# GpSimd writes the normalised tokens; eight tiles transposed by TensorE, eight by the crossbar, with the loads of x on SyncE's queue

**Trace summary.** How to read it: one execution, slowest core, us unless ns; L and a number is a source line. 1 busy time by engine, 2 the same in 40 slices (tenths; PEclk the granted TensorE clock), 3 DMA queues, 4 the chain that set the end, 5 groups by cost and what they waited for, 6 DMA issues and landing times.

```text
span 768.6 us, 9721 instructions; the slowest of 8 cores (760.3 to 768.6 us)
## 1 busy us (share of the span) xinstructions
PE 735.7 (96%) x3904; PEld 384.2 (50%) x3904; DVE 253.7 (33%) x310; ACT 133.9 (17%) x231; POOL 18.9 (2%) x39
## 2 busy tenths in 40 slices
PE   1679999999999999999999999999999999999997
PEld 1467865465466644444444444444444444444443
DVE  5754411011012211272116411461137211641156
ACT  4576701401400011101110011101110111001100
POOL 2100000000000000000000000000000000000000
PEclk9898999999999999999999999999999999999999
DMA  6699600000050092043005300412013300000037
GB/s 189 136 188 153 106 2 1 1 1 0 1 110 1 1 166 54 15 95 55 1 0 110 56 1 0 96 25 46 0 30 80 56 1 1 1 0 1 1 140 298
DMA packets 32620, 42.60 MB, mean 55 GB/s; under 512 B 26160, under 2 KB 26160, under 8 KB 30272
## 3 DMA queue, kind: packets, MB, share of 16 engines
q0 software_dynamic: 4928, 27.30, 17.4%
q1 hardware_dynamic: 27648, 14.68, 8.8%
HBM read 46.17 MB, written 8.39 MB: 71 GB/s over the span
## 4 chain that ended last, share of the span: by engine, by line
PE 93%; DMA 3%; issue 2%; DVE 1%; ACT 1%; SPq 0%; DVEq 0%; ACTq 0%; POOLq 0%
PE ps L393 22%; PE ps L370 22%; PE ps L356 22%; PE ps L305 13%; PE ps L333 5%; PE ps L331 5%; PE ps L329 5%; DMA xnT<-xntok 2%; DMA x_sb<-x 1%; PE ps L286 1%; DVE xntok L524 1%; PE ps L276 0%; DVE st_bn L507 0%; DVE x_sb L602 0%; SPq L225 0%
## 5 line engine op out<-in xcount | busy, mean ns | idle before, releaser
L370 PE MATMUL ps<-xnT,pT_gu 128*128 128x512 bf16 x768 | 173.6, 379 | 0.0
L356 PE MATMUL ps<-xnT,pT_gu 128*128 128x512 bf16 x768 | 173.6, 379 | 0.0
L393 PE MATMUL ps<-ex_hd 128*128 128x512 bf16 x768 | 166.7, 379 | 0.0
L596 DVE TENSOR_TENSOR ex_hd<-scr,ps 128x1024 bf16<-128x1024 f32 x48 | 58.6, 1222 | 279.9 <-ACT scr L497 279.9
L305 PE MATMUL ps<-pT_gu,xnT 128*128 128x256 bf16 (+1 forms) x768 | 119.3, 320 | 12.5 <-DMA xnT<-xntok 10.8
L602 DVE SCALAR_TENSOR_TENSOR x_sb<-ps,x_sb 128x1024 f32<-128x1024 f32 x96 | 117.0, 1223 | 41.9 <-PE ps L393 41.9
L497 ACT ACTIVATE scr<-ps 128x1024 f32<-128x1024 f32 x48 | 49.1, 1023 | 413.5 <-PE ps L370 413.4
L370 PEld LDWEIGHTS ps<-xnT,pT_gu 128*128 128x128 bf16 x768 | 75.2, 98 | 90.6
L393 PEld LDWEIGHTS ps<-ex_hd 128*128 128x128 bf16 x768 | 75.1, 98 | 90.6
L356 PEld LDWEIGHTS ps<-xnT,pT_gu 128*128 128x128 bf16 x768 | 75.1, 98 | 90.5
L305 PEld LDWEIGHTS ps<-pT_gu,xnT 128*128 128x128 bf16 x768 | 77.9, 102 | 52.7 <-issue 13.7
(11 more groups left out here) (32 smaller groups left out, 117.3 us busy)
## 6 DMA issues: line engine op xcount, KB each, us to landing
x_sb<-x POOLq DMA_DIRECT2D x16, 512.0 KB, 6.3
o<-x_sb SPq DMA_DIRECT2D x16, 512.0 KB, 2.7
pT_gu<-wg POOLq DMA_DIRECT2D x6, 1024.0 KB, 8.5
pT_gu<-wu POOLq DMA_DIRECT2D x6, 1024.0 KB, 13.1
ex_hd<-wd POOLq DMA_DIRECT2D x6, 1024.0 KB, 8.0
xnT<-xntok SPq DMA_TRANSPOSE x12, 5.2
pT_gu<-ptile SPq DMA_TRANSPOSE x12, 4.7
sb_id<-ident POOLq DMA_DIRECT2D x1, 32.0 KB, 4.4
```

What stands on the lines that cost most here:

```text
L356: te.matmul(gate[:, q * 512:(q + 1) * 512], wg_sl(b, dc, hcb), xnT_sl(dc, th * 1024 + q * 512, 512), start=(dc == 0), stop=(dc == NDC - 1))
L370: ins = te.matmul(up[:, q * 512:(q + 1) * 512], wu_sl(b, dc, hcb), xnT_sl(dc, th * 1024 + q * 512, 512), start=(dc == 0), stop=(dc == NDC ...
L393: ins = te.matmul(out[:, q * 512:(q + 1) * 512], hact_sl(hcb, tt * 128, 128), wd_sl(b, hcb, q * 512, 512), start=(hcb == 0), stop=(hcb == ...
L596: v.tensor_tensor(out=hact_sl(hcb, th * 1024, 1024), in0=e32_sl(idx), in1=unit2((2 * idx + 1) % 4), op=ALU.mult).then_inc(s_hact, 1)
```

**Timings so far.**

| | us |
|---|---|
| median of 3 runs | 771.05 (769.85 to 772.16) |
| profiled execution | 770.28 |
| its span, slowest core (spans of the cores: 760.3 to 768.6) | 768.6 |
| TensorE matmul busy | 735.7 (96%) |
| VectorE busy | 253.7 (33%) |
| ScalarE busy | 133.9 (17%) |
| GpSimd busy | 18.9 (2%) |

**Reference program.**

```python
xn = _layernorm(x)                       # per core: x is 2048 x 1024, fp32
# attention branch
logp = log_softmax(xn); p = exp(logp)
cross = einsum('bid,bjd->bij', p, logp)
kl = sum(p * logp)[:, :, None] - cross
attn = softmax(-kl);  out_a = einsum('bij,bjd->bid', attn, xn)
# feed-forward branch (integer weights times 1/127, HIDDEN = 3072)
h = silu(xn @ wg.T) * (xn @ wu.T);  out_f = h @ wd.T
return x + out_a + out_f
```

**Patch.** GpSimd writes the xn tokens (x times 1/std plus the negated mean/std) in place of VectorE (which subtracted the mean and multiplied). All loads of x go to SyncE's queue at the start, with no waits; that of tile 0 is split in two halves, each with its own semaphore. EARLY goes from 4 to 8. The score units of query tiles 0 to 7 are listed anew: ten quarters (a quarter is 128 keys by one query tile) at a step, with four query tiles in one unit where all four are ready. In TensorE's order the transposes of p stand ahead of those of xn, with units ahead of, between and behind them; ScalarE evacuates the xn transposes of a tile one step later.

```diff
-EARLY = 4
-AHEAD = 4
+EARLY = 8
+QUARTERS = 10
...
-    todo = [(j, t0, 2) for t0 in (0, 2, 4, 6) for j in range(NT)]
-    at = {}
-    for k in range(NT + 1):
-        ready = [u for u in todo if u[1] + 1 <= k - 2 and u[0] <= k - 1]
-        at[k] = ready[:UNITS_PER_TILE]
-        todo = [u for u in todo if u not in at[k]]
-    at[NT + 1] = todo
+    done, at = set(), {}
+    for k in range(NT + 2):
+        at[k], quarters = [], 0
+        room = QUARTERS if k <= NT else 8 * NT
+        for t0 in (0, 4):
+            for j in range(max(k - 1, 0) if k <= NT else NT):
+                halves = [(j, t, 2) for t in (t0, t0 + 2)
+                          if (j, t) not in done and t + 1 <= k - 2]
+                if len(halves) == 2:
+                    halves = [(j, t0, 4)]
+                for u in halves:
+                    if quarters + u[2] <= room:
+                        at[k].append(u)
+                        quarters += u[2]
+                        done.update((j, t) for t in range(u[1], u[1] + u[2], 2))
     return at
...
+def new_tiles(n):
+    old = set(t for _j, t0, nt in UNITS[:n] for t in range(t0, t0 + nt))
+    _j, t0, nt = UNITS[n]
+    return [t for t in range(t0, t0 + nt) if t not in old]
...
         @block.sync
         def _(sy):
+            for h in range(2):
+                c = slice(h * 512, h * 512 + 512)
+                sy.dma_start(out=xs(0)[:, c],
+                             in_=x_r[:, 0, c]).then_inc(s_x0[h], 16)
+            for t in range(1, NT):
+                sy.dma_start(out=xs(t), in_=x_r[:, t, :]).then_inc(s_x[t], 16)
             for k in range(EARLY, NT + 1):
...
         @block.gpsimd
         def _(g):
-            g.dma_start(out=xs(0), in_=x_r[:, 0, :]).then_inc(s_x[0], 16)
             g.dma_start(out=sb_id[:, :], in_=id_hbm[:, :]).then_inc(s_id, 16)
-            for t in range(1, NT):
-                if t >= AHEAD:
-                    g.wait_ge(s_mv, t - AHEAD + 1)
-                g.dma_start(out=xs(t), in_=x_r[:, t, :]).then_inc(s_x[t], 16)
+            for t in range(NT):
+                g.wait_ge(s_nmr, t + 1)
+                g.tensor_scalar(
+                    out=xtok_sl(t, 0, D), in0=xs(t),
+                    scalar1=st_rstd[:, t:t + 1], scalar2=st_nmr[:, t:t + 1],
+                    op0=ALU.mult, op1=ALU.add).then_inc(s_xnc, 1)
...
-            for k in sorted(UNITS_AT):
+            for k in range(NT + 2):
                 units = len(UNITS_AT[k])
-                for _u in range(units // 2):
+                before = units // 2
+                between = (units - before) // 2
+                for _u in range(before):
+                    score(n)
+                    n += 1
+                if 1 <= k <= EARLY:
+                    transp_p(k - 1)
+                for _u in range(between):
                     score(n)
                     n += 1
                 if k < EARLY:
                     transp_xn(k)
-                if 1 <= k <= EARLY:
-                    transp_p(k - 1)
-                for _u in range(units - units // 2):
+                for _u in range(units - before - between):
                     score(n)
                     n += 1
...
         ScalarE, for k in range(NT + 3):
+                if 1 <= k <= EARLY:
+                    evac_xnT(k - 1)
                 if k < NT:
                     exp_tile(k)
...
-                if k < EARLY:
-                    evac_xnT(k)
...
         VectorE, stats(t) and the loop over the tiles:
-                v.wait_ge(s_x[t], 16)
+                v.wait_ge(s_x[t] if t else s_x0[0], 16)
...
+                if t == 0:
+                    v.wait_ge(s_x0[1], 16)
...
                     neg_mean_rstd(k)
-                    xn_tok(k)
```

More of the change, by code:

```diff
@@ L28 @@
 EPS = 1e-5
-EARLY = 4
-AHEAD = 4
+EARLY = 8
+QUARTERS = 10
 def score_units():
-    todo = [(j, t0, 2) for t0 in (0, 2, 4, 6) for j in range(NT)]
-    at = {}
-    for k in range(NT + 1):
-        ready = [u for u in todo if u[1] + 1 <= k - 2 and u[0] <= k - 1]
-        at[k] = ready[:UNITS_PER_TILE]
-        todo = [u for u in todo if u not in at[k]]
-    at[NT + 1] = todo
+    done, at = set(), {}
[13 more added lines that the diff above has]
+                        done.update((j, t) for t in range(u[1], u[1] + u[2], 2))
     return at
-UNITS_PER_TILE = 5
 UNITS_AT = score_units()
@@ L61, in score_before, with last_unit @@
                default=-1)
-def last_unit(sg, keys=NT):
-    return max(n for n, (j, t0, _n) in enumerate(UNITS)
-               if t0 // 4 == sg and j < keys)
+def last_unit(sg):
+    return max(n for n, (j, t0, _n) in enumerate(UNITS) if t0 // 4 == sg)
+def new_tiles(n):
+    old = set(t for _j, t0, nt in UNITS[:n] for t in range(t0, t0 + nt))
+    _j, t0, nt = UNITS[n]
+    return [t for t in range(t0, t0 + nt) if t not in old]
 def build_nc():
@@ L119, in build_nc @@
         s_id = sem("ident_in")
+        s_x0 = [sem("x_in0_half%d" % h) for h in range(2)]
         s_x = [sem("x_in%d" % t) for t in range(NT)]
@@ L130, in build_nc @@
         s_nmr = sem("neg_mean_rstd")
-        s_xnc = sem("xn_tok")
         s_rs = sem("recip_sum")
@@ L138, in build_nc @@
         s_acc = sem("out_acc")
+        s_xnc = sem("xn_tok")
         s_lnv = sem("lnvar")
@@ L295, in score @@
                     te.wait_ge(s_xnTd[j], 16)
[L296 to L300, removed]
+                for t in new_tiles(n):
+                    if t < EARLY:
+                        te.wait_ge(s_pTe, t + 1)
+                    else:
                         te.wait_ge(s_pTd[t], 16)
@@ L318, in attend @@
                 if ii == 0:
+                    te.wait_ge(s_const, 2)
                     te.wait_ge(s_pTe, EARLY)
                     te.wait_ge(s_xnTe, EARLY)
-                    te.wait_ge(s_const, 2)
                 if ii == 1:
@@ L467, in evac_score @@
                              bias=st_nls[:, j:j + 1]).then_inc(s_m1e, 1)
-            a.wait_ge(s_const, 2)
+            a.wait_ge(s_const, 1)
             a.activation(st_warm[:, :], st_eps[:, :], AF.Ln,
@@ L520, in neg_mean_rstd @@
                     op0=ALU.mult, op1=ALU.mult).then_inc(s_nmr, 1)
[L522 to L528, removed]
             def p_tok(t):
```

**Forecast.** TensorE was taken to bound the kernel, busy 735.7 of 768.6 us. Gains of 10.8 (crossbar waits), 4 (gaps) and 3 (clock) less 7.6 (transposes) and 1.5 (new waits) gave 8.7, rounded to 8: 763 us, range 757 to 769.

**After the run.** Faster: a run takes 2.3% less time than it did.

The changed kernel takes 753.38 us (752.92 to 753.72, four runs) against 770.98 us before: ratio 0.9771 with a 95% interval of 0.9754 to 0.9788, 17.6 us less.

A forecast was written before the change was run, and what follows sets the result against it.

The forecast's parts named there:

- the sign: Whole kernel: faster by over 0.3%, chance 0.87; within 0.3% 0.07; slower by over 0.3% 0.06.
- The place: End of the first stage's score units, at 99 us: the time moves only by how soon they end.
- The idle time: TensorE's first-stage waits for VectorE's xn tokens (16.0 us) and DMA transposes (10.8 us), to shrink with the change.
- 10.8 us of crossbar waits: TensorE's waits for DMA transposes of xn: to go nearly whole, as eight early tiles let loads finish first.
- 4 us of early gaps: First stage: 4 us back of the 6 us of later token waits and the other early gaps.
- 1.5 us of new waits: Charge against the gain: about 1.5 us for new waits of ScalarE and DMA.
- The clock: TensorE's clock loss from 35 to 71 us, about 6 us: 3 counted back as gaps close.
- The extra transposes: TensorE's 8 more batches of eight transposes, about 0.95 us each: 7.6 us against the gain.
- The other side of the forecast: GpSimd over 5 us a tile, TensorE waiting at eight early transposes: adds some 10 us, about 775 us; slower overall 0.06.
- two to three times: GpSimd's token step: two to three times VectorE's 0.81 us, still fitting a tile's step of about 4 us.

The follow-up runs named there:

- older keys: Kernel before with a score unit taking a tile's keys only two steps after that tile (before: one step), nothing else changed: 769.33 us, ratio 1.0011.

**Why the forecast had the sign and half the size.**

**Main cause.** The part of the change that gained most by itself is that the loads of x left GpSimd's DMA queue for SyncE's, the one the crossbar transposes are on. With that alone the kernel before ran at 0.9908 of its time (7.1 us off). The changed kernel with its loads held back on GpSimd's queue took 762.86 us, against 754.06 us with them held back on SyncE's queue. Beside GpSimd's loads an xn transpose took up to 11.4 us to land in the kernel before, and up to 16.4 us in a variant of it with older keys; with the loads held back on SyncE's queue, up to 6.8 us (each on the slowest core). TensorE runs its score matmuls in written order, so one late transpose stopped it for up to 5.9 us on the slowest core of the kernel before, and the granted clock was 0.51 and 0.50 in the stretches that followed two of the waits. Together with eight early tiles and loads that are not held back, the queue gave 9.8 of the 17.6 us; the other 7 to 8 us came with GpSimd's tokens, the new list of units and the new order of a step.

The runs show the effect of this move, not its mechanism. Two other things moved with the queue: the traces list GpSimd's queue as software_dynamic and SyncE's as hardware_dynamic, and on SyncE's queue a load is issued in turn with the transposes. No run puts the loads on a second queue of the hardware kind, or gives them the same times of issue on both queues.

The Trainium skill (DMA: Bandwidth & Descriptors, in Queues, rings and completion order) says that each DMA engine takes turns between the queues it has work for, a packet at a time. By that rule a transpose loses turns to the loads of another queue, and transposes did land later there (up to 11.4 against 6.7 us in the kernel before). Why one should lose up to 10 us, and not just its turn, no run here shows. The Trainium skill (SBUF — State Buffer, the note on "The DVE blocks DMA" trap) has another rule: while VectorE runs an operation of its two-port mode, GpSimd cannot write the descriptors of its loads, and the DMA engines sit idle. These waits do not look like that: the DMA share was 1.44 in the stretch of 54 to 63 us of the changed kernel with GpSimd's loads, and those loads landed in a median of 4.2 us, as SyncE's did (in the kernel before 6.3 against 4.7 us).

**The place was right.** The forecast said that all that matters is when the first stage's score matmuls end. The first attention product moved from 98.8 to 81.15 us, 17.6 us, which is the whole gain.

**The idle time was well sized in sum.** Forecast were 10.8 us of crossbar waits and 4 us of early gaps back, less 1.5 us of new waits, 13.3 us. TensorE's idle time fell by 14.2 us (28.5 to 14.4). No new waits for the crossbar or ScalarE came, and none of the later token waits went: they were 6.0 us before and 6.1 after; the early gain was the start, 1.7 us, and two short waits, 1.7 us.

**The clock was under-counted (first failed step).** The forecast counted 3 of 6 us back "as gaps close". All of it came back: the two slow stretches cost 5.3 us, and the granted clock of the changed kernel reads 1.00 throughout. Taking half of it had no ground in a row: behind the gap that went, the slow stretch went as well.

**The extra transposes were over-charged (second failed step).** The forecast priced eight more batches of eight transposes at the mean of the old ones, about 0.95 us, 7.6 us in all. That mean is of batches early in the kernel: seven of the eight took 1.01 to 1.06 us, the last, at 27.6 us, 0.61 us. The eight new ones lie later, and there a batch between score matmuls takes 0.45 to 0.60 us, as the changed kernel's critical chain shows (start, time until the next piece; L299 transposes p, L309 xn, L327 are score matmuls):

```profile
30.46 0.45 PE ps L299 x8
30.91 0.60 PE ps L309 x8
31.51 4.33 PE ps L327 x24
35.83 0.45 PE ps L299 x8
36.28 0.87 PE ps L327 x8
37.15 0.45 PE ps L309 x8
```

The busy time of all transposes rose from 7.8 to 12.1 us, 4.3 us. The sum of the forecast, 8.7 us, fell 8.9 us short of 17.6: 2.3 us of clock, 3.3 us of transposes and 0.9 us of idle time (14.2 for 13.3). The last 2.4 us lie in TensorE's busy time (5.3 of clock less 4.3 of transposes leaves 1.0 of the 3.5 us it lost); 0.9 of them are the wider units (64 x 0.88 against 23 x 1.73 and 18 x 0.87 us), for which the forecast had no term; the rest was not taken apart.

**The reason for the lost crossbar waits was half of it (third failed step)**, though their size was right. The forecast had the waits go because eight early tiles let the loads finish first, and gave the queue of the loads no part. In the changed kernel the loads are indeed over by 35 us (the DMA share is 0.01 from there to 39.6 us), and only then, at 39.6 us, is the first DMA transpose issued. But that is not needed: with the loads held back on SyncE's queue, the last one issued at 57 us between the transposes, TensorE waited 0.9 us and the kernel took 754.06 us. With four early tiles and all else as changed it took 755.63 us, with one wait of 4.7 us. In the kernel before, eight early tiles alone cut the waits from 10.5 to 4.6 us (means of eight cores), but their transposes took 4.9 us more, and the time stayed where it was (ratio 0.9994). The queue alone cut the waits to 6.2 us at no such price, and made them short (2.9 us at most instead of 7.2). Both together, with loads that are not held back, left 0.2 us. Not run was the changed kernel with all loads issued at once from GpSimd's queue, so whether the queue still matters once the loads are over first stays open.

**GpSimd was no risk.** The other side of the forecast was a GpSimd step of over 5 us, priced at some 10 us and 775 us (10 us on top of 763 us would be 773); GpSimd writes a token tile in 1.19 us. Giving the tokens back to VectorE cost 1.0 us by the medians, within the interval. The Trainium skill (GPSIMD Engine Reference, Engine selection) calls one-input elementwise work on GpSimd roughly line-rate; 1.19 against VectorE's 0.81 us agrees with that better than with the forecast's two to three times.

**What stays open.** How the last 7 to 8 us split between the order of a step, the older keys, the wider units and the tokens. Undoing the tokens or the wider units alone cost about 1 us each, and older keys alone in the kernel before brought nothing (ratio 1.0011). The traces say where the time lies. From the kernel before with the whole DMA side (eight early tiles, all loads at once on SyncE's queue) to the changed kernel, the first attention product moved from 87.9 to 81.2 us on the slowest cores; TensorE's idle time ahead of it fell by 4.5 us and its busy time by 2.2 us. Of the idle time 1.3 us are the earlier start, and 2.8 us are short waits for ScalarE, VectorE and the crossbar (1.1, 0.9, 0.5 and 0.3 us) that are gone. Which part of the change removed them, no run shows, as none takes the order by itself. And why a transpose is late beside loads from GpSimd's queue stays open too.

**What to carry to other kernels.**

When an engine waits for a transfer that should be quick, look first at what else is in flight and from which queue it was issued: here moving the plain loads onto the transposes' own queue was worth 7 us by itself, starting the consumer later was worth nothing, and using the crossbar less cut the waits by half but cost about as much in matmuls. Count a wait of TensorE together with the slow clock behind it, and price added matmuls by rows from the stretch in which they will run. Here eight early tiles and the queue of the loads each removed about half of the same waits, and undoing single parts of the changed kernel showed losses of 0.7 to 2.3 us at first; it took one part alone in the old kernel, and the waits of all cores, to see what each does.

**What was not expected of the hardware.**

- A DMA transpose of 128x1024 16-bit values landed in 3.1 us at best on the slowest core of every kernel, and in up to 16.4 us beside loads from GpSimd's queue, at a DMA share of 1.1 to 1.7 with little moved (62 GB/s at 1.49).
- GpSimd made 128x1024 16-bit values of fp32 by multiply and add with two per-partition scalars in 1.19 us, steadily over 16 tiles, while VectorE's statistics half-tiles beside it kept their 0.68 to 0.70 us.
- Up to about 17 us of the changed kernel a batch of eight transposes took 1.01 us, and from 20 us on 0.61 us, at a granted clock that reads 1.00 in both: that column does not account for the difference, and no run shows what does.
- With all loads of x issued at once, tile 1's statistics began at 9.45 us and VectorE had waited 2.7 us for it, although the first half of tile 0 was there at 3.9 us. It is not the number of loads: with only tiles 0 to 3 issued at the start they began at 9.65 us.
